# A two-modality cross-attention kernel: the first modality's value products in three rounded passes, and a new order of the calls on every engine

### What is the reference?

```python
def _cma(x1, x2, ln1_g, ln1_b, ln2_g, ln2_b, Wq, bq, Wk, bk, Wv, bv, Wo, bo):
    scale = Wq.shape[1] ** (-0.5)                     # E = 512
    q = (_ln(x1, ln1_g, ln1_b)) @ Wq + bq
    x2n = _ln(x2, ln2_g, ln2_b)
    k = x2n @ Wk + bk
    v = x2n @ Wv + bv
    attn = softmax(einsum('bqe,bke->bqk', q, k) * scale)
    return einsum('bqk,bke->bqe', attn, v) @ Wo + bo

# text (16, 256, 512); audio, video (16, 256, 256); all float32
out_a = _cma(text, audio, ...)
out_v = _cma(text, video, ...)
output = out_a + out_v + text
return _ln(output, ln_g, ln_b) @ fc_W + fc_b + output
```

### What was edited?

All eight value-weight blocks are now split (before, only the four of the second modality): `output_weights` takes the branch with three passes for both. ScalarE makes the first modality's high parts, VectorE its low parts. TensorE computes all four joined products of the second modality's `M` before the second batch's projection, and turns all four context blocks before `project(2)`. The contexts are loaded ahead of the second modality's query-key weights, and the linear layer's weights ahead of the second modality's value weights. `t_ready` becomes one semaphore for each modality. The lists of all engines are in a new order from there on.

```diff
-        t_full, t_ready = sem("t_full"), sem("t_ready")
+        t_full, t_ready = sem("t_full"), [sem(f"t{m}_ready") for m in (0, 1)]
-        SPLIT_VO = [(1, e) for e in range(EC)]
+        SPLIT_VO = [(m, e) for m in (0, 1) for e in range(EC)]
@@ loads (SP)
             load_x(1)
+            load_ctx(0)
+            load_ctx(1)
             load_qk(1, 0)
             load_qk(1, 1)
-            load_ctx(0)
+            load_biases()
             load_qk(1, 2)
             load_qk(1, 3)
-            load_ctx(1)
-            load_biases()
             load_vo(0, 0)
             load_vo(0, 1)
+            load_fc()
             load_vo(1, 0)
             load_vo(1, 1)
-            load_fc()
@@ TensorE
             joined_weights(1, 1)
             turn_z1(1)
+            joined_weights(1, 2)
+            joined_weights(1, 3)
+            key_term(0)
             project_batch(0, 1)
             project_batch(1, 1)
-            key_term(0)
-            joined_weights(1, 2)
             turn_z2(0)
             turn_z2(1)
-            joined_weights(1, 3)
+            turn_z2(2)
+            turn_z2(3)
+            project(2)
+            key_term(1)
+            row_terms()
             scores(0)
+            row_term_columns()
             scores(1)
-            row_terms()
-            project(2)
-            turn_z2(2)
-            key_term(1)
-            turn_z2(3)
-            row_term_columns()
             project(3)
+            turn_probs(0)
             output_weights(0)
             scores(2)
-            turn_probs(0)
+            turn_probs(1)
             scores(3)
             output_weights(1)
-            turn_probs(1)
+            turn_probs(2)
             output_weights(2)
             output_weights(3)
-            turn_probs(2)
+            turn_probs(3)
             context(0)
             context(2)
-            turn_probs(3)
+            constant_row(0)
             context(1)
             context(3)
-            constant_row(0)
+            constant_row(1)
             output(0)
             output(1)
-            constant_row(1)
+            turn_y(0)
             output(2)
-            turn_y(0)
+            turn_y(1)
             output(3)
-            turn_y(1)
             turn_y(2)
             linear(0)
+            turn_y(3)
             linear(1)
-            turn_y(3)
@@ ScalarE: hi_vo of modality 0 and hi_fc wait for the bias products
+                else:
+                    act.wait_ge(bias_products, 2 * EC)
@@ ScalarE, the order from hi_z1(1, 3) to the fourth exp, as it is after
+            hi_M(1, 0)
+            hi_M(1, 1)
+            hi_M(1, 2)
+            bias_product(1, 3)
+            hi_M(1, 3)
+            hi_vo(0, 3)
+            query_product(1, 0)
+            query_product(1, 1)
+            query_product(1, 2)
+            evict_t(0)
+            query_product(1, 3)
+            evict_z2(0)
+            hi_fc(0)
+            hi_vo(0, 0)
+            hi_vo(0, 1)
+            hi_fc(1)
+            evict_z2(1)
+            evict_t(1)
+            hi_vo(1, 0)
+            evict_z2(2)
+            hi_vo(1, 1)
+            row_terms()
+            hi_vo(1, 3)
+            hi_vo(1, 2)
+            hi_vo(0, 2)
+            exp(0)
+            hi_fc(2)
+            normalise(0)
+            exp(1)
+            evict_z2(3)
+            normalise(1)
+            evict_probs(0)
+            hi_fc(3)
+            hi_WA(0)
+            evict_probs(1)
+            exp(2)
+            normalise(2)
+            exp(3)
...
@@ VectorE, the order from norm_x(1) to lo_WA(0), as it is after
+            norm_x(1)
+            ctx_moments(0)
+            ctx_moments(1)
+            lo_z1(1, 0)
+            lo_z1(1, 1)
+            lo_z1(1, 2)
+            lo_z1(1, 3)
+            norm_ctx(0)
+            norm_ctx(1)
+            key_term(0)
+            lo_M(1, 0)
+            lo_M(1, 1)
+            lo_M(1, 2)
+            output_row(0, 0)
+            lo_M(1, 3)
+            output_row(0, 1)
+            lo_vo(0, 1)
+            output_row(0, 2)
+            key_term(1)
+            output_row(0, 3)
+            lo_vo(0, 0)
+            output_row(1, 0)
+            evict_t(2)
+            row_max(0)
+            row_terms()
+            exp_biases(0)
+            linear_row(0)
+            row_max(1)
+            invert(0)
+            exp_biases(1)
+            output_row(1, 1)
+            lo_vo(0, 2)
+            linear_row(1)
+            invert(1)
+            output_row(1, 2)
+            lo_vo(0, 3)
+            evict_t(3)
+            lo_WA(0)
...
@@ GpSimd
             rstd_x(0)
+            sum_bias_products(0)
             rstd_x(1)
-            sum_bias_products(0)
+            sum_products(0)
             rstd_ctx(0)
-            sum_products(0)
             rstd_ctx(1)
...
```

More of the change, by code:

```diff
@@ L374, in scores @@
                 m, b = divmod(k, B)
-                pe.wait_ge(t_ready, 2 * m + 2)
+                pe.wait_ge(t_ready[m], D2C)
                 pe.wait_ge(zc_ready, 2 * m + 2)
@@ L391, in output_weights @@
                 if m == 0:
-                    pe.wait_ge(t_ready, D2C + j + 1)
+                    pe.wait_ge(t_ready[1], j + 1)
                 else:
@@ L582, in evict_t @@
                 act.wait_ge(u_ready, m + 1)
-                copy(tT[:, k, :], t_banks[k][:], bias=u_col[:, m, j:j + 1]).then_inc(t_ready, 1)
+                copy(tT[:, k, :], t_banks[k][:], bias=u_col[:, m, j:j + 1]).then_inc(t_ready[m], 1)
             def evict_z2(k):
@@ L656, in _ @@
             hi_z1(0, 3)
+            bias_product(0, 3)
             hi_M(0, 0)
@@ L662, in _ @@
             query_product(0, 1)
-            bias_product(0, 3)
             query_product(0, 2)
             query_product(0, 3)
+            bias_product(1, 0)
+            bias_product(1, 1)
+            bias_product(1, 2)
             hi_z1(1, 0)
@@ L669, in _ @@
             hi_z1(1, 3)
[L670 to L676, removed]
             hi_M(1, 0)
             hi_M(1, 1)
+            hi_M(1, 2)
             bias_product(1, 3)
+            hi_M(1, 3)
+            hi_vo(0, 3)
             query_product(1, 0)
-            hi_M(1, 2)
-            hi_M(1, 3)
             query_product(1, 1)
             query_product(1, 2)
+            evict_t(0)
             query_product(1, 3)
+            evict_z2(0)
[8 more added lines that the diff above has]
+            hi_vo(1, 1)
             row_terms()
-            hi_vo(1, 0)
-            hi_vo(1, 1)
-            evict_z2(2)
+            hi_vo(1, 3)
+            hi_vo(1, 2)
+            hi_vo(0, 2)
             exp(0)
-            hi_vo(1, 2)
-            hi_fc(0)
+            hi_fc(2)
+            normalise(0)
+            exp(1)
             evict_z2(3)
-            hi_vo(1, 3)
-            normalise(0)
+            normalise(1)
             evict_probs(0)
-            hi_fc(1)
+            hi_fc(3)
             hi_WA(0)
-            exp(1)
-            normalise(1)
+            evict_probs(1)
             exp(2)
+            normalise(2)
+            exp(3)
+            evict_probs(2)
             hi_WA(1)
-            exp(3)
+            hi_row(1)
+            normalise(3)
             hi_WA(2)
[L705 to L709, removed]
             hi_WA(3)
-            normalise(3)
+            evict_probs(3)
             hi_row(0)
-            hi_row(1)
-            evict_probs(3)
             hi_c(0)
             hi_c(1)
+            constant_row(0)
             hi_c(2)
-            constant_row(0)
             hi_c(3)
+            constant_row(1)
             centre_y(0)
-            constant_row(1)
             hi_y(0)
             centre_y(1)
+            hi_y(1)
             centre_y(2)
-            hi_y(1)
+            hi_y(2)
             centre_y(3)
-            hi_y(2)
             hi_y(3)
@@ L795, in evict_t @@
                 dve.wait_ge(u_ready, m + 1)
-                nc.vector.tensor_scalar(tT[:, k, :], t_banks[k][:], u_col[:, m, j:j + 1], None, ALU.add).then_inc(t_ready, 1)
+                nc.vector.tensor_scalar(tT[:, k, :], t_banks[k][:], u_col[:, m, j:j + 1], None, ALU.add).then_inc(t_ready[m], 1)
             def row_terms():
@@ L905, in _ @@
             constants()
+            scaled_gains()
             x_moments(0)
@@ L909, in _ @@
             lo_z1(0, 1)
-            scaled_gains()
             lo_z1(0, 2)
             lo_z1(0, 3)
+            x_moments(1)
             lo_M(0, 0)
@@ L916, in _ @@
             lo_M(0, 3)
-            x_moments(1)
+            norm_x(1)
             ctx_moments(0)
-            norm_x(1)
+            ctx_moments(1)
             lo_z1(1, 0)
@@ L923, in _ @@
             lo_z1(1, 3)
-            ctx_moments(1)
+            norm_ctx(0)
+            norm_ctx(1)
             key_term(0)
[L926 to L930, removed]
             lo_M(1, 0)
@@ L933, in _ @@
             lo_M(1, 2)
+            output_row(0, 0)
             lo_M(1, 3)
+            output_row(0, 1)
[4 more added lines that the diff above has]
```

(45 more changed lines are left out.)

### Where does the old version spend its time?

One profiled execution on the slowest core, in us unless ns is written; L12 is line 12 of the kernel. 1 busy time (PEld: TensorE's weight loads), 2 busy tenths in 40 slices (PEclk: granted clock), 3 DMA queues, 4 the chain that ended last, 5 costly groups with the idle time before them and its releaser, 6 DMA issues.

```text
span 98.5 us, 1392 instructions; the slowest of 8 cores (95.9 to 98.5 us)
## 1 busy us (share of the span) xinstructions
PE 91.9 (93%) x460; PEld 75.2 (76%) x460; DVE 56.8 (58%) x128; ACT 45.5 (46%) x96; POOL 37.7 (38%) x48
## 2 busy tenths in 40 slices
PE   5981999999899999999999999999999999999990
PEld 5951798998799875887478846888888787888880
DVE  1015361993959899489102894994708828640931
ACT  5021263910628962636929865967532325242000
POOL 6003000079850249510892000004572299983000
PEclk9999669999999999999999999999999999999999
DMA  1999999999999500000000000000000000000154
GB/s 19 300 221 306 271 295 362 296 325 314 308 333 313 197 3 0 7 0 0 0 0 0 0 0 0 0 0 0 0 0 7 0 0 0 3 0 0 69 220 144
DMA packets 4477, 10.62 MB, mean 108 GB/s; under 512 B 499, under 2 KB 755, under 8 KB 4470
## 3 DMA queue, kind: packets, MB, share of 16 engines
q1 hardware_dynamic: 4326, 10.51, 33.5%
q10 hardware_dynamic: 144, 0.02, 0.1%
HBM read 9.48 MB, written 1.05 MB: 107 GB/s over the span
## 4 chain that ended last, share of the span: by engine, by line
PE 87%; DMA 8%; DVE 1%; SPq 1%; issue 0%; ACT 0%
PE prod L287 41%; PE turn L287 38%; DMA qk<-in_qk_dram 8%; PE turn L317 2%; PE turn L461 1%; PE prod L370 1%; PE prod L422 1%; PE prod L461 1%; PE turn L422 1%; PE turn L370 1%; DVE z L891 0%; DVE z1T L734 0%; SPq L231 0%; ACT z1T L545 0%; SPq L228 0%
## 5 line engine op out<-in xcount | busy, mean ns | idle before, releaser
L287 PE MATMUL prod<-qk 128*128 128x258 f32 x64 | 16.1, 401 | 2.5 <-DMA qk<-in_qk_dram 2.5
L287 PEld LDWEIGHTS prod<-qk 128*128 128x128 f32 x64 | 12.2, 199 | 4.6 <-DMA qk<-in_qk_dram 2.9
L287 PE MATMUL turn<-z1T,M 128*128 128x256 f32 (+1 forms) x72 | 12.4, 325 | 0.4 <-DVE z1T L734 0.4
L287 PEld LDWEIGHTS turn<-z1T,M 128*128 128x128 f32 x72 | 10.4, 188 | 1.9 <-issue 0.6
L997 POOL TENSOR_TENSOR vo_lo<-vo,vo_hi 128x770 fp32r<-128x770 f32 x4 | 7.2, 1824 | 5.8 <-ACT vo_hi L545 5.8
L1000 POOL TENSOR_TENSOR u_prod<-u_prod 128x514 f32<-128x514 f32 x6 | 7.0, 1160 | 6.0 <-ACT u_prod L545 5.7
L734 DVE TENSOR_TENSOR z1T<-turn,z1T 128x256 fp32r<-128x256 f32 (+1 forms) x10 | 4.5, 473 | 5.9 <-ACT z1T L545 5.9
L545 ACT ACTIVATE u_prod<-qk 128x257 f32<-128x257 f32 x8 | 4.0, 511 | 7.8 <-DMA qk<-in_qk_dram 7.1
L287 PE MATMUL turn<-vo 128*128 128x512 f32 x16 | 7.2, 591 | 0.0
L997 POOL TENSOR_TENSOR row_parts<-c_row,row_parts 128x512 fp32r<-128x512 f32 x1 | 1.3, 1270 | 15.3 <-ACT row_parts L545 15.3
L545 ACT ACTIVATE z1T<-turn 128x256 fp32r<-128x256 f32 (+1 forms) x10 | 3.9, 429 | 6.2 <-PE turn L317 6.1
(11 more groups left out here) (129 smaller groups left out, 203.9 us busy)
## 6 DMA issues: line engine op xcount, KB each, us to landing
qk<-in_qk_dram SPq DMA_DIRECT2D x8, 385.0 KB, 10.1
vo<-in_vo_dram SPq DMA_DIRECT2D x4, 770.0 KB, 17.0
x_in<-in_x_dram SPq DMA_DIRECT2D x2, 512.0 KB, 8.1
fcW<-in_L_xattn_fc_W_dram SPq DMA_DIRECT2D x1, 1024.0 KB, 18.7
out_dram<-z SPq DMA_DIRECT2D x3, 256.0 KB, 3.3
z<-in_ctx_dram SPq DMA_DIRECT2D x1, 512.0 KB, 12.4
z<-in_fside_BxSxS_dram SPq DMA_DIRECT2D x1, 512.0 KB, 14.2
out_dram<-z SPq DMA_DIRECT2D x2, 128.0 KB, 1.9
```

What stands on the lines that cost most here:

```text
L287: return nc.tensor.matmul(out, l, r, start=start, stop=stop)
```

### What were the times without the change?

| | |
|---|---|
| median of 3 runs | 101.2 us (100.89 to 101.44) |
| profiled execution, span of the slowest core | 98.5 us |
| spans of the 8 cores | 95.9 to 98.5 us |
| TensorE matmul busy | 91.9 us (93%) |
| VectorE busy | 56.8 us (58%) |
| ScalarE busy | 45.5 us (46%) |
| GpSimd busy | 37.7 us (38%) |
| data read from HBM | 9.48 MB, nearly all in the first 34 us |

### What did the forecast say?

TensorE was taken to bound the kernel from 25.42 us to the end. From 101.2 us, less 1.3 for the passes and 0.5 for the removed wait, plus 0.7 of new waits: 100.1 us, range 98.9 to 102.2.

### What happened to the run time?

Faster: a run takes 1.4% less time than it did.

| | before | after |
|---|---|---|
| median of 4 runs | 101.32 us (100.89 to 102.60) | 99.40 us (98.82 to 99.69) |
| ratio | | 0.986 (95% interval 0.983 to 0.990) |
| span of the slowest core, profiled execution | 98.5 us | 97.3 us (its own time 99.14 us) |
| TensorE matmul / VectorE / ScalarE / GpSimd busy | 91.9 / 56.8 / 45.5 / 37.7 us | 92.4 / 58.5 / 49.1 / 37.7 us |

The changed kernel is 1.4% faster. The ratio is taken from the fast runs of both kernels alone, so it is not the quotient of the two medians.

What follows compares the result with a forecast made beforehand.

Steps and rivals of the forecast that it cites:

- The sum: Whole kernel: 101.2 us, less 1.3 and 0.5 saved on TensorE's chain, plus 0.7 of new waits, gives 100.1 us.
- the removed wait: After the second turn of x: ScalarE 0.39, VectorE 0.44, issue 0.14 leave the chain; 0.5 us won net.
- The price of the passes: First modality's two value products on TensorE: 2.78 us each as rounded passes instead of 3.44, 1.3 us won.
- The added work on the other engines: Low parts on VectorE, high parts on ScalarE: last low part 0.3 us late, similar close meetings 0.4 us more.
- The later loads: Second modality's query-key weights, loaded later: land some 4 us ahead of use, so cost nothing.
- The slower case: VectorE's normalisation of both contexts stretches; ScalarE's chain holds TensorE before third projection and at probabilities: 102.8 us; slower 0.22.

Runs made afterwards that it cites:

- the four experiments: Changed kernel with full-precision first-modality value products, 1.004; x moments moved back, 0.985; that plus old load order, 0.983; second batch's projection ahead of joined products, 1.012.

### Why was the prediction right in the total, and where it was off?

**The cause.** The changed kernel is 1.4% faster (ratio 0.986), mainly because TensorE, which in both kernels is busy practically without a gap from 24 us to the end, has less to do there: the first modality's two value products take 2.80 us each as three rounded passes, in place of 3.44 in full precision. That is 1.28 us. To measure the rest, both kernels were run again side by side on one chip, with the full clock on all cores (98.67 and 97.59 us). There TensorE's stretch from the second turn of x to the end was 71.83 us before and 69.88 after the change, 1.95 less. What is left, 0.67 us, belongs to the new order; 0.54 of it stands in the chain of waits of the slowest core: the turn and the wait for ScalarE's high and VectorE's low parts of x took 1.41 us (22.25 to 23.66), and now the turn alone takes 0.87, as TensorE goes on with products that are ready. Ahead of the stretch 0.57 us were lost, so that 1.4 us are won. With the two products put back in full precision and the new order kept, the kernel took 1.004 of the time of before (0.999 to 1.009): without the passes nothing was won.

**The sum** was 1.3 us for the passes and 0.5 for the removed wait, less 0.7 for new waits: 1.1 us won, 100.1 us. The first two came out. The 0.7 did not come, and a loss of 0.57 us that the sum does not have came in its place. To this extent the right total is luck.

**The price of the passes** was forecast as 1.3 us and came out so. A matmul of 512 columns costs 0.86 us in full precision (3.44 us for four, of two instructions each) and 0.70 us as three rounded ones (2.80 for four). The Trainium skill, "FP8 and Floating Point Precision", section "TensorE Precision Notes", counts four passes for true FP32, high and low parts of both operands. Four passes to three would be 1.33 to 1; the trace has 1.23 to 1, so the price is taken from the rows. At a granted clock of 0.95, which the kernel with the products put back had in its profile, the full precision product took 3.59 us and the rounded one still 2.80.

**The removed wait** was forecast as 0.5 us net and measured 0.54 in the chain, and 0.67 as what is left of the stretch. A kernel that puts the second batch's projection back ahead of the joined products took 1.012 (1.005 to 1.020) of the time of before, but that is more than this wait. The wait for the parts of x came back with 0.2 us only, 1.5 to 2.0 us of waits for ScalarE came with it, and on four cores, the slowest among them, the granted clock fell to 0.50 right behind them and cost some 1.6 us more.

**The added work on the other engines** was forecast to make TensorE wait 0.7 us at four places: the last low part of the first value product, the turned probabilities, the score row terms and the first turn of y. This step failed. The profiles show no wait of TensorE's matmuls at any of them on any core; the last wait of 0.2 us or more in the side-by-side run ends before 16.3 us. The closest meeting is the low part that was forecast 0.3 us late (first profile of the changed kernel, slowest core: VectorE, then the load of TensorE's weights for the block that waits for it, then the block's first matmul):

```profile
47.55 0.95 DVE L741 TENSOR_TENSOR vo_lo<-vo,vo_hi 128x770 fp32r<-128x770 f32 x1
48.61 0.19 PEld L287 LDWEIGHTS turn<-vo_hi 128*128 128x128 f32 x1 [0.22 <-issue]
48.66 0.45 PE L287 MATMUL turn<-vo_hi 128*128 128x512 f32 x1
```

The part is ready at 48.50, and the weight load, which had been idle for 0.22 us, starts 0.11 us later. The product takes 2.86 us here, and 2.85 to 2.87 on all eight cores at full clock, where the first modality's other product takes 2.80. The profile names no releaser for the load; by these times the meeting cost about 0.06 us and not 0.3. VectorE was busy 14.57 of 16.70 us there and cost next to nothing, because each piece was just in time. The forecast price of one low part, 0.9 us, measured 0.955; it does not follow from the row that it was said to come from, as 749 ns for 512 columns would give 1.13 us for 770 in proportion.

**The wait that was not forecast** has nearly the size of the one that did not come. VectorE now takes the moments of the second half of x, which wait for a load, ahead of its four low parts of the first modality's joined weights. On the slowest core of the side-by-side run the load landed at 14.28 us, the last joined product was done by 15.6, and the first projection had to stand until 16.23. From the start of the last sixteen joined instructions of the first modality to the projection it is 4.15 us with the change and 3.43 before, in the median of the cores. With that one call put back, it was 3.43 again. The prediction followed the chain from the second turn of x on, and this move lies ahead of it: the diff as printed begins VectorE's list just behind the moved call. Whether putting it back makes the whole kernel faster stays open: that kernel's ratio, 0.985 (0.980 to 0.991), cannot be told from the changed one's, and the two ran on different chips. With the old order of the loads on top it was 0.983 (0.978 to 0.987), which the intervals do not separate either.

**The later loads** were said to land 4 us ahead of use. This was wrong, and the prediction gives no row for it. On core 0 the second modality's first query-key weights landed just at use; its chain in the first profile of the changed kernel passes through them:

```profile
5.67 13.82 DMA qk<-in_qk_dram
...
19.54 3.75 PE prod L287 x16
```

TensorE waited 0.25 us for them there, 0.54 us on core 1 for the second of these loads, and on no core of the side-by-side run as long. Why a load takes 13.82 us from issue to landing on one core was not looked into.

**The slower case,** ScalarE's chain holding TensorE ahead of the third projection because the contexts' normalisation stretches on VectorE, did not come: eight of these operations took 2.67 us together, where four had taken 3.19 in the kernel before. The profiles of the changed kernel show one wait at this place, of 0.19 us, on one core. Its 102.8 us came without a sum. That the chain is a real risk was seen when the projection was put back in front: the 1.5 to 2.0 us of waits for ScalarE appeared at that very place.

### What carries over to other kernels?

Where one engine is full, price a change by that engine's instructions in both forms, in rows of the same kernel, and then follow only the operands that arrive last; a second engine at 87% busy cost 0.06 us here, as each piece was in time. Read the whole list of an engine for calls that moved, also ahead of the stage that the change is about: one call that waits for a load, put before work that waits for nothing, gave back a third of what the rest had won. When an experiment brings a wait back, look at the clock behind it too, core by core, before its time is put down to the wait. Compare two kernels on the same chip and core by core at the same granted clock before reading a gain of one per cent from spans.

### What did the runs show of the hardware?

On the chip of the four experiments, all eight cores of the three variants that keep the three passes ran, in their profiles, at a granted clock of 0.81 for 11 to 19 us between 16 and 37 us, and came back to 1.00 while TensorE stayed busy. The kernel before had the same mean clock on this chip as two of these variants (0.94 to 0.97 over the span, against 0.96 to 0.97 in their profiles). On the chip of the last two runs both kernels ran at 0.994 or more on every core in all 20 side-by-side runs, and the kernel before was 2.6 us faster than on the other chip (98.67 against 101.31); but in 6 of 19 further runs of it there, single cores or pairs had a mean of 0.82 to 0.98. The Trainium skill, "TensorE: Matmul & The Clock Gate", section "Seeing it yourself", tells of a peak-current limit that takes a die to 13/16 of the clock, 0.81, once three of its cores run dense matmuls, and holds it while the load lasts. The 0.81 agrees with it; the return to 1.00 does not, nor do the side-by-side runs, as there eight busy cores kept the full clock. In the first profile of the changed kernel the lowered stretch came in pairs of cores with the same mean clock: 0.971 on cores 2 and 3, 0.980 on 4 and 5, 0.989 on 6 and 7, none on 0 and 1.

The fall to 0.50 is another one. With the projection put back in front, it came on four cores right behind a wait of 1.0 to 1.2 us of TensorE, and four others with the same wait were spared; in the first profile of the kernel before it came on one core behind a wait of 2.47 us, and a core that had waited 1.99 us was spared.
